# A decoder step in one kernel: expert routing in two groups by cards, rows gathered on GpSimd, context loads in two turns, and a new table of turns

## The chip, the cores and the metric

One core of a Trainium2 chip runs the whole kernel. The metric is the device time in microseconds (us) of one execution.

## What is computed

Two decoder layers over x of 16 batches, 256 tokens and 256 features, in float32, with a layer norm in front of every part. The reference, cut:

```python
x = x + _L0_attn_ref(_layernorm(x), ...)     # each token sees itself and 8 before it
x = x + _L0_xattn_ref(_layernorm(x), ctx, ctx, mask, ...)   # 77 context rows, 16 heads
x = x + _L0_ffn_ref(_layernorm(x), ...)      # ternary weights, 8-bit activations
x = x + _L1_attn_ref(_layernorm(x), ...)     # linear attention with a running state
x = x + _L1_xattn_ref(_layernorm(x), ctx, ctx, ...)
x = x + _L1_ffn_ref(_layernorm(x), ...)
# _L1_ffn_ref
logits = jnp.einsum('bsh,eh->bse', x, router_w)             # 8 experts
probs = jax.nn.softmax(logits, axis=-1)
weights, indices = jax.lax.top_k(probs, 2)
weights = weights / (weights.sum(axis=-1, keepdims=True) + 1e-06)
gate, up = jnp.split(jnp.einsum('bsh,ehi->bsei', x, w13), 2, axis=-1)
y = jnp.einsum('bsei,eih->bseh', _silu(gate) * up, w2)
return (jnp.take_along_axis(y, indices[..., None], axis=2) * weights[..., None]).sum(axis=2)
```

## The kernel before, in words

**Streams and rounds.** The work of a batch is cut into four streams: A (windowed attention), C0 (cross attention and the ternary FFN), L (linear attention), C1 (second cross attention, then the router). In round `it` stream A works on batch `it`, C0 on `it - 1`, L on `it - 2`, C1 on `it - 3`. Rounds run from -1 to 18; 4 to 14 are a hardware loop, so its order is one for all of them. In round 16 A has ended, in 17 C0 too, in 18 only C1's last batch (15) is left. Each stream's code on each engine is a generator that yields after every step, and a string per engine sets the turns: `ORDER` for all rounds, `FILL` for -1 and 0, `DRAIN` for 18. A small letter is a step of the round's batch (a, b, c, d for A, C0, L, C1), a capital one the head of that stream's next batch (statistics, root, norm, transposes, first projection), `x` a step of the expert tiles, `p` one of the late plan. Each engine runs its own string in order; a step that waits for a semaphore holds up all behind it.

**Routing.** Per batch VectorE takes the logits and works out the two experts, their gates and each token's place among its expert's rows in some 37 small instructions (`route`, L1580 to 1636), with a ScalarE exponential and two small TensorE products between. GpSimd (L566 to 577) then scatters the normalised rows, each with token number and gates appended (`ROW` = 260 numbers), to `sorted_rows` by four indirect DMAs.

**Experts.** The sorted rows are worked off in `NJ` = 71 tiles of 128 rows. `make_plan` (L1664) on VectorE lists for each tile its expert and first row; the first `N_SURE` = 52 tiles are certain before batch 15 is routed. ScalarE's `load` (L816) reads the first row from the plan into a register and fetches the tile in one DMA. TensorE transposes it (`rows_T`, L1227), multiplies (`gate_up` L1239, `inner_T` L1250, `down` L1260), VectorE works out gate and token (`row_gate`, `targets`), ScalarE scales (`y_of`), and GpSimd's `scatter` (L597) adds the 128 rows to `sum_scratch` by an indirect DMA that waits for the one before to land. `N_DRAIN` = 8 tiles run between the steps of round 18, the others in loops behind it. SP writes three padding blocks behind each expert's rows (L474), loads the weights of experts 0 to 3 behind round 15 and of 4 to 7 behind round 17.

**Context.** SP's `load_ctx` (L375) fetches for the head of C0 or C1 the keys (8 DMAs) and values (6 DMAs) of a batch in one turn.

**What holds the turn of a round.** C1's head of the next batch needs L's output `x_out_L` (TensorE L936, VectorE L1370), its statistics (L1357, L1363), the root on GpSimd (`rstd`, L319 to 530), the norm on ScalarE (L639), and then TensorE's transposes (L921). GpSimd's string puts `D` (C1's head) behind the last `d`, which is the four scatters:

```python
    "Pool": "bdddbccbadbdDBCA",
```

## Time and profile before

| | us |
|---|---|
| median of 3 runs (lowest, highest) | 1881.24 (1878.96, 1881.38) |
| the profiled execution's own time | 1880.68 |
| its span | 1878.8 |

| engine | busy us | share | instructions |
|---|---|---|---|
| TensorE, matmul | 1627.8 | 87% | 9842 |
| VectorE | 1016.7 | 54% | 2911 |
| ScalarE | 771.9 | 41% | 1786 |
| GpSimd | 548.2 | 29% | 839 |

Busy times are of instructions that compute; a line with a small q behind the engine (SPq, ACTq) is of its queue of DMA issues. A number in brackets behind a timeline's line is how long the engine was idle before it, and what released it. PEclk is the mean clock that TensorE was granted, as a share of full speed.

### The profile page before, as it was taken

The page shows a single profiled execution, that of the slowest core. Times are in us where ns is not written, and L with a number is a line of the kernel's source. Part 1 is how long each engine was busy: PE and PEld are TensorE (multiplying, and loading weights), DVE is VectorE, ACT ScalarE, POOL GpSimd, SP SyncE. Part 2 cuts the span into 40 slices and gives each one's busy share as a digit, 9 for nine tenths or more (in the row PEclk, how much of TensorE's full clock was granted, in tenths as well). Part 3 has the DMA queues.
Part 4 walks back from the last instruction along what each step waited for, and adds up shares of the span by engine and source line. Part 5 has one row for each costly group of instructions (what it writes and reads, how often), then busy time and mean ns, then how long its engine had stood idle before and what let it go on. Part 6 is the DMA issues. An engine that isn't in the chain of part 4 may idle for free. (4 is left out here: it accounts for less than half of the span.)

```text
span 1878.8 us, 32851 instructions
## 1 busy us (share of the span) xinstructions
PE 1627.8 (87%) x9842; PEld 1237.3 (66%) x9843; DVE 1016.7 (54%) x2911; ACT 771.9 (41%) x1786; POOL 548.2 (29%) x839
## 2 busy tenths in 40 slices
PE   3778898988989989889898898987869999999995
PEld 3656676866768768677686776855545556665563
DVE  1145576766767667685676866755354333333331
ACT  2334364463644636446265363533313233333331
POOL 2012224133242332422424324232112322222222
PEclk9878898999989999999899998988669999999998
DMA  5310111111101111011111111130061222222224
GB/s 172 81 34 17 20 22 23 27 31 29 22 21 29 27 29 22 21 40 16 29 22 26 35 15 30 26 147 21 8 224 35 51 42 45 44 43 42 45 45 109
DMA packets 201768, 82.96 MB, mean 44 GB/s; under 512 B 158212, under 2 KB 196596, under 8 KB 199924
## 3 DMA queue, kind: packets, MB, share of 16 engines
q1 hardware_dynamic: 173248, 49.96, 11.7%
q0 software_dynamic: 13296, 17.83, 5.5%
q10 hardware_dynamic: 15172, 14.50, 2.7%
q8 instruction: 28, 0.46, 0.1%
q14 instruction: 24, 0.20, 0.0%
HBM read 47.64 MB, written 38.80 MB: 46 GB/s over the span
## 5 line engine op out<-in xcount | busy, mean ns | idle before, releaser
L1239 PE MATMUL ps<-w_experts,hT 128*128 x568 | 263.4, 606 | 5.3 <-issue 2.6
L561 POOL TENSOR_TENSOR s_C<-s_C,small_C 128x616 f32<-128x616 f32 x64 | 84.7, 1324 | 413.1 <-DVE small_C L1438 413.1
L1239 PEld LDWEIGHTS ps<-w_experts,hT 128*128 128x128 f32 x568 | 103.2, 192 | 115.5 <-issue 115.3
L1710 DVE SCALAR_TENSOR_TENSOR th<-th,ps 128x512 f32<-128x512 f32 x71 | 48.8, 688 | 208.0 <-ACT th L839 208.0
L1036 PEld LDWEIGHTS ps<-vmain_C,pT_C 128*128 128x128 f32 x1024 | 132.8, 198 | 26.5 <-ACT pT_C L721 16.0
L1036 PE MATMUL ps<-vmain_C,pT_C 128*128 128x34 f32 x1024 | 136.3, 279 | 11.6 <-ACT pT_C L721 11.5
L1260 PE MATMUL ps<-w_experts,innerT 128*128 x568 | 136.1, 383 | 1.3 <-ACT innerT L853 0.8
L713 ACT ACTIVATE s_C<-s_C 128x512 f32<-128x512 f32 x128 | 80.9, 632 | 112.7 <-DVE s_C L1442 49.9
L606 POOL DMA_INDIRECT sum_scratch<-y,to x71 | 110.5, 1556 | 35.7 <-issue 35.7
L1260 PEld LDWEIGHTS ps<-w_experts,innerT 128*128 128x128 f32 x568 | 103.5, 192 | 13.6 <-issue 2.2
L1433 DVE TENSOR_TENSOR s_C<-ps,tab 128x616 f32<-128x616 f32 x32 | 25.6, 800 | 157.9 <-PE ps L1021 156.4
L921 PE MATMUL ps<-tab,h_C 128*128 128x128 f32 x192 | 42.7, 364 | 76.3 <-ACT h_C L639 76.3
L319 POOL TENSOR_TENSOR small_C<-tab 128x1 f32<-128x1 f32 x80 | 18.0, 225 | 305.7 <-DVE posi_C L1632 177.7
L928 PE MATMUL ps<-hT_C,w 128*128 128x256 f32 x256 | 96.0, 539 | 12.8 <-ACT hT_C L647 12.7
L1021 PE MATMUL ps<-kbd_C,qT_C 64*128 64x308 f32 x512 | 99.2, 476 | 7.6 <-DVE o_C L1455 3.1
L983 PE MATMUL ps<-pT_A,vw_A 128*128 128x96 f32 (+2 forms) x704 | 93.1, 294 | 9.2 <-DVE pT_A L1404 9.2
L604 POOL TENSOR_TENSOR ticks<-tab 128x1 f32<-128x1 f32 x71 | 13.1, 184 | 299.8 <-ACT y L846 294.3
L539 POOL TENSOR_TENSOR s_A<-s_A,small_A 128x1408 f32<-128x1408 f32 x16 | 41.0, 2562 | 197.3 <-DVE small_A L1400 197.3
L983 PEld LDWEIGHTS ps<-pT_A,vw_A 128*128 128x128 f32 x704 | 90.2, 209 | 12.7 <-issue 12.4
L720 ACT ACTIVATE pT_C<-ps 128x512 f32<-128x512 f32 x128 | 76.4, 597 | 47.8 <-PE ps L1030 47.5
L846 ACT ACTIVATE y<-ps,gate 128x256 f32<-128x256 f32 x71 | 33.7, 474 | 146.0 <-PE ps L1260 74.2
L928 PEld LDWEIGHTS ps<-hT_C,w 128*128 128x128 f32 x256 | 66.6, 274 | 35.0 <-ACT hT_C L647 22.9
(270 smaller groups left out, 3749.7 us busy)
## 6 DMA issues: line engine op xcount, KB each, us to landing
hin<-sorted_rows ACTq DMA_DIRECT2D x71, 130.0 KB, 2.1
w_experts<-in_w SPq DMA_DIRECT2D x8, 1024.0 KB, 10.5
vw_A<-v_scratch SPq DMA_DIRECT2D x256, 22.0 KB, 1.8
w<-in_proj SPq DMA_DIRECT2D x4, 1024.0 KB, 8.6
x_A<-in_x SPq DMA_DIRECT2D x16, 256.0 KB, 3.0
v_scratch<-v_A SPq DMA_DIRECT2D x16, 256.0 KB, 2.2
kbd_C<-keys_of_context SPq DMA_DIRECT2D x256, 9.6 KB, 1.6
sum_scratch<-x_out_C SPq DMA_DIRECT2D x16, 256.0 KB, 2.2
```

What stands on the lines that cost most here:

```text
L561: pool.tensor_tensor(t["s"][:, u % 2], t["s"][:, u % 2], mx.unsqueeze(2).broadcast_to([P, HH, SC]), ALU.subtract).then_inc(s["shift_p"], 1)
L606: pool.indirect_dma_start(acc_dram[0:rows, :], bass.IndirectOffsetOnAxis(ap=to[:, q:q + 1], axis=0), y[:, q], None, compute_op=ALU.add).th ...
L713: act.activation(pairs[:, :, 0:P], pairs[:, :, 0:P], ACT.Exp, scale=DH ** -0.5)
L720: act.activation(t["pT"][:, 0:NP4 * P], t["ps"][:, 0, :], ACT.Copy)
L921: last = pe.transpose(t["ps"][:, bank, kk * S + tile * P:kk * S + tile * P + P], src[:, tile, kk * P:(kk + 1) * P], ident)
L928: last = pe.matmul(t["ps"][:, bank, at:at + S], w[:, mat, k, half * P:(half + 1) * P], t["hT"][:, k, :], start=(k == 0), stop=(k == KD - 1))
L983: return pe.matmul(dst, t["vw"][:, j, half * P:(half + 1) * P], pT[:, j + 1 - n_j:j + 1, half, :, RADIUS:RADIUS + n_q], start=True, stop=True)
L1021: last = pe.matmul(t["ps"][:, g, 0:HG * SC], t["qT"][rows, half, tile * P:(tile + 1) * P], t["kbd"][rows, half], start=True, stop=True)
L1036: pe.matmul(o[:, r * 2 * DV:(r + 1) * 2 * DV], t["pT"][:, r * P:(r + 1) * P], t["vmain"][:, half * NP4 + r], start=(r == 0), stop=False, s ...
L1239: last = pe.matmul(gu[:, q, g], hT[:, q, k], w13(e, k, g), start=(k == 0), stop=(k == KD - 1))
L1260: last = pe.matmul(psY[:, q], innerT[:, q, c], w2(e, c), start=(c == 0), stop=(c == NC - 1))
L1710: dve.scalar_tensor_tensor(th[:, q], th[:, q], 1.0, gu[:, q, 0], ALU.add, ALU.mult).then_inc(gated_done, 1)
```

## The change

It does these things:

- `route` leaves the rounds. C1's lane ends with a copy of the logits to SBUF (VectorE L1537) and a store of the normalised rows, in token order and without columns added, to `rows` (SP L452).
- Routing is done for groups of batches: 0 to 11 in rounds 16 and 17 (`route_group(0)`, turns `r` of the new table `ROUTE`), 12 to 15 as `p` turns of round 18. The same steps run over 24 and 8 token tiles at once. Places come from a running sum over tiles.
- What is scattered is a card of two numbers per token and expert, the token and its gate (`scatter_cards`, GpSimd L644: 48 indirect DMAs for group 0, 16 for group 1). SP then loads the cards of every tile (`load_cards`, L477: 40 and 31 DMAs, each at a row read from the plan).
- GpSimd gathers the rows of tile j + 4 by the tokens on the cards, in front of the scatter-add of tile j (`gather`, L615). The gate is read from the card; `load`, `row_gate` and `targets` go. The first four gathers stand in front.
- `N_SURE` is 40 instead of 52, `N_DRAIN` 14 instead of 8.
- Keys and values are loaded in two turns (`load_keys`, `load_values`), and all tables of turns are new.

```diff
-N_SURE = ((2 * (B - 1) * S - E * (P - 1)) // P) // 2 * 2
+GROUPS = ((0, B - 4), (B - 4, B))
+N_SURE = ((2 * GROUPS[0][1] * S - E * (P - 1)) // P) // 2 * 2
-N_DRAIN = 8
-N_EARLY = 8
+N_DRAIN = 14
...
@@ sync @@
-                        load_ctx(t, i, n)
+                        load_keys(t, i, n)
+                        yield
+                        load_values(t, i, n)
                         yield
...
+                        after(sp, t, "norm", n, 2)
+                        sp.dma_start(rows_dram[bass.ds(n * S, S), :].rearrange("(t p) c -> p t c", p=P), t["h6"][:, :, :]) \
+                          .then_inc(t["sem"]["rows_out"], 16)
+                        yield
...
+            def load_cards(i):
+                lo, n = ((0, N_SURE), (N_SURE, N_LATE))[i]
+                with sp.Fori(lo, lo + n) as j:
+                    row = sp.value_load(plan[0:1, 1, bass.ds(j, 1)], min_val=0, max_val=E * CAP)
+                    sp.dma_start(cards[:, bass.ds(j, 1)].rearrange("p o c -> p (o c)"), cards_dram[bass.ds(row, P), :]) \
+                      .then_inc(cards_in[i], 16)
+
             def other_weights():
+                sp.wait_ge(plan_step, PLAN_SURE)
+                sp.wait_ge(carded, 16 * N_CARDS[0])
+                load_cards(0)
                 for e in range(E // 2):
                     announce(e)
...
+            def last_cards():
+                sp.wait_ge(pads_ready, N_PADS)
+                sp.wait_ge(carded, 16 * sum(N_CARDS))
+                for e in range(E + 1):
+                    row = E * CAP if e == E else sp.value_load(row_now[0:1, e:e + 1], min_val=0, max_val=E * CAP)
+                    sp.dma_start(cards_dram[bass.ds(row, P), :], pads[:, :]).then_inc(padded, 16)
+                sp.wait_ge(plan_step, PLAN_SURE + PLAN_LATE)
+                sp.wait_ge(padded, 16 * (E + 1))
+                load_cards(1)
@@ gpsimd @@
-                        for e in range(2):
-                            for tile in range(TB):
-                                pool.indirect_dma_start(
-                                    hs_dram[:, :], bass.IndirectOffsetOnAxis(ap=t["posi"][:, e, tile:tile + 1], axis=0),
-                                    t["h6"][:, tile, :], None).then_inc(s["sorted"], 16)
-                        yield
...
+            def gather(j, q):
+                if j < N_SURE:
+                    pool.wait_ge(cards_in[0], 16 * N_SURE)
+                else:
+                    pool.wait_ge(cards_in[1], 16 * N_LATE)
+                if j >= 2:
+                    pool.wait_ge(hT_ps, j - 1)
+                rows = GROUPS[0][1] * S if j < N_SURE else B * S + P
+                pool.indirect_dma_start(hin[:, q], None, rows_dram[0:rows, :],
+                                        bass.IndirectOffsetOnAxis(ap=cards[:, j, 0:1], axis=0)).then_inc(h_in[q], 16)
...
+            def scatter_cards(i):
+                n = N_CARDS[i] // 2
+                pool.wait_ge(placed, i + 1)
+                for tile in range(n):
+                    for k in range(2):
+                        pool.indirect_dma_start(cards_dram[:, :], bass.IndirectOffsetOnAxis(ap=card_at[:, k, tile:tile + 1], axis=0),
+                                                card[:, tile, k, :], None).then_inc(carded, 16)
+                    yield
...
             def tiles():
-                after(pool, tC1, "stored", B - 1, 0)
+                after(pool, tC1, "rows_out", GROUPS[0][1], 0)
+                after(pool, tC1, "stored", GROUPS[0][1], 0)
+                for j in range(4):
+                    gather(j, j % 2)
+                    yield
                 for j in range(N_DRAIN):
+                    gather(j + 4, j % 2)
+                    yield
                     scatter(j, j % 2)
                     yield
...
@@ vector @@
-                        yield from route(t, n, step)
+                        after(dve, t, "r_ps", n, 1)
+                        dve.tensor_copy(logits[:, bass.ds(n, 1)].rearrange("p o c -> p (o c)"), t["ps"][:, 1, 0:TB * E]) \
+                           .then_inc(s["logits"], 1)
+                        yield
...
 DRAIN = {
-    "Pool": "dddxdxxxdxxxx",
+    "Pool": "dxdxdxxxxxxxdxxxxxxxxxxxxxxxxxxxxxppppppppxx",
```

**Order, TensorE at the turn of a round.** The end of the loop's round, from L's output on; a row says line, instruction, what it waits for. First before, then with the change.

```order
L921 MATMUL ps<-tab,o_L 128x128 [waits o_sb_L]
L936 MATMUL ps<-w,oT_L 128x256 [waits oT_L]
L936 MATMUL ps<-w,oT_A 128x256 [waits oT_A]
L1077 MATMUL ps<-identb,hq_C 128x128 [waits norm_C0]
L1084 MATMUL ps<-ternT,hTb_C 128x256 [waits hT_C0]
L921 MATMUL ps<-tab,h_C 128x128 [waits norm_C1,pos_C1]
L928 MATMUL ps<-hT_C,w 128x256 [waits hT_C1]
L921 MATMUL ps<-tab,h_C 128x128 [waits norm_C0,x_out_C0]
L921 MATMUL ps<-tab,h_L 128x128 [waits norm_L]
L928 MATMUL ps<-hT_C,w 128x256 [waits hT_C0]
```

```order
L968 MATMUL ps<-tab,o_L 128x128 [waits o_sb_L]
L968 MATMUL ps<-tab,h_C 128x128 [waits norm_C1]
L1123 MATMUL ps<-identb,hq_C 128x128 [waits norm_C0]
L983 MATMUL ps<-w,oT_L 128x256 [waits oT_L]
L1141 MATMUL ps<-wr,hT_C 128x8 [waits hT_C1]
L1130 MATMUL ps<-ternT,hTb_C 128x256 [waits hT_C0]
L983 MATMUL ps<-w,oT_A 128x256 [waits oT_A]
L968 MATMUL ps<-tab,h_C 128x128 [waits norm_C1,logits_C1]
L975 MATMUL ps<-hT_C,w 128x256 [waits hT_C1]
L968 MATMUL ps<-tab,h_C 128x128 [waits norm_C0,x_out_C0]
L975 MATMUL ps<-hT_C,w 128x256 [waits hT_C0]
```

Between L's transposes and its projection (`oT_L`) now stand C1's router transposes and the FFN's; behind it the router, the FFN and A's output stand in front of C1's head (`norm_C1`). C0's head projection has moved up to right behind its transposes.

**Order, GpSimd at the start of round 18, with the change.** `x_out_L<-x_out_L,bo` adds a bias, the steps on `s_C` are the shifts of C1's first two units.

```order
L583 TENSOR_TENSOR x_out_L<-x_out_L,bo 128x512 [waits norm_C1]
L624 DMA hin<-rows,cards 128x256 [waits cards_in0,stored_C1,rows_out_C1]
L592 TENSOR_TENSOR s_C<-s_C,small_C 128x616 [waits mx_C1]
L624 DMA hin<-rows,cards 128x256 [waits cards_in0]
L592 TENSOR_TENSOR s_C<-s_C,small_C 128x616 [waits mx_C1]
L624 DMA hin<-rows,cards 128x256 [waits e_hT_ps,cards_in0] x3
```

Before, the two shifts followed the bias with nothing between; the first gather, which waits for the cards of all 40 tiles, now stands in front of the first shift.

**Order, SP at the end of round 17, with the change.**

```order
L452 DMA rows<-h_C 128x2x256 [waits norm_C1]
L386 DMA kbd_C<-keys_of_context 16x2x77 [waits o_ps_C1]
L386 DMA kbd_C<-keys_of_context 16x2x77 x7
L393 DMA vmain_C<-values_of_context 77x8x16
L394 DMA vmain_C<-values_of_context 51x8x16
L397 DMA vtail_C<-values_of_context 26x2x16 x4
L480 UNCONDITIONAL_BRANCH [waits carded,plan_step]
L481 TENSOR_LOAD plan
L482 DMA cards<-sorted_cards 128x2
L480 COMPARE_AND_BRANCH
L463 DMA w_experts<-in_w 128x2048 [waits weights_in0,weights_in1,weights_in2,weights_in3,x_out_L]
```

The loop that loads the cards stands behind the store of batch 14's rows and the context loads of batch 15, and in front of the weights of experts 4 to 7.

## Rows read from the trace of the kernel before

**Rows 1.** Windows: steady rounds, round 17, expert loop; the first line names the columns.

```profile
core 0: us, PE busy (x) PEld busy (x) DVE busy (x) ACT busy (x) POOL busy (x), PEclk, DMA share, GB/s
456.00:1154.00 698.00, 624.30 (x4572) 514.88 (x4572) 482.71 (x1356) 346.63 (x828) 232.63 (x379) 0.95 0.13 25
...
1306.00:1376.00 70.00, 52.95 (x284) 39.19 (x284) 30.72 (x100) 20.96 (x48) 14.94 (x26) 0.67 0.06 15
...
1464.00:1853.00 389.00, 384.18 (x1416) 234.29 (x1416) 125.23 (x387) 124.63 (x257) 112.57 (x129) 1.00 0.27 43
```

**Rows 2.** Timeline, TensorE, one round: start us, us, instructions, [idle before].

```profile
587.42 1.99 PE L936 MATMUL ps<-w,oT_C 128*128 128x256 f32 x8 [0.93 <-ACT oT_C L735]
...
592.52 1.06 PE L1095 MATMUL ps<-wr,hT_C 128*128 128x8 f32 x8 [0.69 <-ACT hT_C L647]
...
604.82 1.99 PE L936 MATMUL ps<-w,oT_L 128*128 128x256 f32 x8 [0.69 <-ACT oT_L L789]
...
609.28 0.61 PE L1084 MATMUL ps<-ternT,hTb_C 128*128 128x256 bf16 x4 [0.52 <-DVE hTb_C L1503]
614.30 0.94 PE L921 MATMUL ps<-tab,h_C 128*128 128x128 f32 x4 [4.41 <-ACT h_C L639]
615.92 3.78 PE L928 MATMUL ps<-hT_C,w 128*128 128x256 f32 x8 [0.69 <-ACT hT_C L647]
```

**Rows 3.** Timelines, same round: VectorE (three lines), then GpSimd.

```profile
593.62 0.17 DVE L1592 COPY small_C<-ps 128x16 f32<-128x16 f32 x1 [1.16 <-PE ps L1095]
...
605.53 0.17 DVE L1632 CAST posi_C<-small_C 128x2 int32<-128x2 f32 x1
...
609.21 0.24 DVE L1363 BATCH_NORM_AGGREGATE small_C<-small_C 128x2 f32<-128x6 f32 x2
...
610.29 0.96 POOL L575 DMA_INDIRECT sorted_rows<-h_C,posi_C  x1 [0.30 <-issue]
611.27 0.31 POOL L319 TENSOR_TENSOR small_C<-tab 128x1 f32<-128x1 f32 x1
```

**Rows 4.** Timeline, SP's queue, same round.

```profile
610.20 0.41 SPq L406 DMA_DIRECT2D x_A<-in_x  x1
```

**Rows 5.** Page, costliest groups (one line); DMA view, landings.

```profile
L606 POOL DMA_INDIRECT sum_scratch<-y,to x71 | 110.5, 1556 | 35.7 <-issue 35.7
...
sum_scratch<-y,to POOLq DMA_INDIRECT x71, 3.8
...
sorted_rows<-h_C,posi_C POOLq DMA_INDIRECT x64, 2.6
```

**Rows 6.** Timeline, SP's queue, round 17: context loads.

```profile
1356.89 4.00 SPq L380 DMA_DIRECT2D kbd_C<-keys_of_context  x8
...
1362.64 3.64 SPq L388 DMA_DIRECT2D vtail_C<-values_of_context  x4
```

**Rows 7.** Source L821, ScalarE's queue in round 18, source L474.

```profile
L821 ACTq TENSOR_LOAD <-plan x71: 274/278/490, 1402.1 to 1834.7; - x71
...
1402.97 1.47 ACTq L822 DMA_DIRECT2D hin<-sorted_rows  x2
...
L474 SPq DMA_DIRECT2D sorted_rows<-pads x9: 372/383/3427, 1384.7 to 1399.4; - x9
```

**Rows 8.** Timelines, rounds 17 and 18: TensorE (three lines), then GpSimd.

```profile
1371.72 3.31 PE L936 MATMUL ps<-w,oT_L 128*128 128x256 f32 x8 [0.69 <-ACT oT_L L789]
...
1407.16 0.69 PE L1227 MATMUL ps<-tab,hin 128*128 128x128 f32 x2
...
1463.69 0.41 PE L1227 MATMUL ps<-tab,hin 128*128 128x128 f32 x2 [3.42 <-ACT innerT L853]
...
1389.74 1.22 POOL L561 TENSOR_TENSOR s_C<-s_C,small_C 128x616 f32<-128x616 f32 x1 [7.60 <-DVE small_C L1438]
```

**Rows 9.** Chain that ended last: two tiles apart.

```profile
1799.79 3.69 PE ps L1239 x8
...
1811.81 3.69 PE ps L1239 x8
```

More of the change, by code:

```diff
@@ L319, in carry, with run @@
             eng.tensor_tensor(t["small"][:, col:col + 1], table("row"), table("row"), ALU.add)
-        def run(eng, engine, stages, it, context, tiles, late):
+        def run(eng, engine, stages, it, context, route, tiles, late):
             programs = {}
@@ L325, in run @@
                 programs["x"] = context
+            if isinstance(it, int) and it in ROUTE:
+                programs["r"] = route
             if isinstance(it, int) and it == LAST:
@@ L348, in iterate @@
                     between[it]()
-                run(eng, engine, stages, it, context, tiles, late)
+                run(eng, engine, stages, it, context, route, tiles, late)
         programs = ctx.enter_context(ExitStack())
@@ L625, in _ @@
-            scatter(NJ - 1, 0)
+            after(pool, tC1, "rows_out", B, 0)
+            for j in range(N_DRAIN, NJ):
+                if j + 4 < NJ:
+                    gather(j + 4, j % 2)
+                scatter(j, j % 2)
         @block.scalar
@@ L814, in context, with rows_sb @@
                     yield
[L816 to L824 removed]
+            def rows_sb(j, q):
                 act.wait_ge(hT_ps, j + 1)
@@ L1097, in lane @@
                         last.then_inc(s["r_ps"], 1)
-                        yield
-                        after(pe, t, "gates", n, 1)
-                        chosen = t["small"][:, 402:402 + TB * E]
-                        pe.matmul(t["ps"][:, 1, 0:TB * E], table("before"), chosen, start=True, stop=True)
-                        pe.matmul(t["ps"][:, 1, TB * E:2 * TB * E], table("ones"), chosen, start=True, stop=True) \
-                          .then_inc(s["r_ps"], 1)
                         yield
@@ L1276, in tiles, with route_part, route, late @@
                     yield
-            def none():
-                return
-                yield
+            def route_part(i, bank):
+                n = NT if i == 0 else TB * (GROUPS[i][1] - GROUPS[i][0])
+                pe.wait_ge(gates, i + 1)
+                picked = chosen[:, 0:n].rearrange("p t e -> p (t e)")
+                pe.matmul(bank[:, 0:n * E], table("before"), picked, start=True, stop=True)
+                pe.matmul(bank[:, NT * E:(NT + n) * E], table("ones"), picked, start=True, stop=True).then_inc(route_ps, 1)
+                yield
+            def route():
+                after(pe, tA, "x_out", B, 0)
+                yield from route_part(0, tA["ps"][:, 0])
+            def late():
+                after(pe, tC1, "logits", B, 0)
+                yield from route_part(1, tC1["ps"][:, 0])
             iterate(pe, "TensorE", {"A": stage_A, "C0": stage_cross(tC0, 0), "L": stage_L, "C1": stage_cross(tC1, 1)}, context(),
-                    tiles(), none())
+                    route(), tiles(), late())
             def step(j, q):
@@ L1742, in tiles, with route @@
                     yield
-                    row_gate(j + 1, 1 - j % 2)
-                    yield
-                    targets(j, j % 2)
-                    yield
+            def route():
+                dve.memset(pads[:, 1:2], 0).then_inc(pads_ready, 1)
+                dve.tensor_scalar(pads[:, 0:1], table("row"), float(DUMP), None, ALU.add).then_inc(pads_ready, 1)
+                yield from route_group(0, tA["ps"][:, 0])
+                after(dve, tC0, "x_out", B, 0)
+                yield from count_tiles(False)
+                yield from make_plan(0, N_SURE, True)
+                assert done[0] == PLAN_SURE, done
             def late():
+                yield from route_group(1, tC1["ps"][:, 0])
+                dve.tensor_copy(row_now[:, :], next_row[0:1, :]).then_inc(pads_ready, 1)
                 yield from count_tiles(True)
@@ L1755, in _ @@
             iterate(dve, "VectorE", {"A": stage_A, "C0": stage_cross(tC0, 0), "L": stage_L, "C1": stage_cross(tC1, 1)}, context(),
-                    tiles(), late())
+                    route(), tiles(), late())
             def step(j, q):
@@ L1797 @@
 KV_OUTS = 14
-N_DVE_INIT = 14
+N_DVE_INIT = 13
 def arrays_of(i):
```

358 lines of the change are left out of this document (172 added, 186 removed).

## The prediction

> **What bounds the kernel now.** I read the windows by stage first, then one round of the steady loop on TensorE, then VectorE and GpSimd in that round, then the end of the last rounds and the expert loop. In the windows the reader is to see that TensorE is the bound in two very different ways [rows 1]. In the steady rounds (456 to 1154 us, nine rounds of 77.5 us) it is busy 624.3 of 698 us at a mean granted clock of 0.95: 8.2 us a round idle, and some 3.9 us a round lost to the low clock level (0.05 of 77.5). From 1464 us on it is busy 384.2 of 389 us at 1.00, which is the expert loop. Between them round 17 (70 us) ran at 0.67 with TensorE busy 53.0 us: few streams are left there and each waits for its own chain.
>
> Where the 8.2 us of a round go is in one round of TensorE [rows 2]: one wait of 4.41 us for the normalised C1 input (h_C) at the turn of the round, and 0.93, 0.69, 0.69, 0.52 and 0.69 us, each a trip to ScalarE or VectorE for a transposed tile that TensorE asks for at once. After the long wait eight passes of 128x256 take 3.78 us, against 1.99 us for eight of the same shape at 604.82: that is the clock at its lower level (1.2 against 2.4 GHz), 1.8 of the 3.9 us.
>
> VectorE spends the stretch from 593.62 to 605.53 us on 37 small route instructions of about 0.17 us, spaced 0.2 us, with C0's and L's own steps threaded between them [rows 3]. GpSimd then issues four scatters of sorted rows (0.96 us each, 0.30 between), the last at 610.29, and only at 611.27 begins the reciprocal root for C1's input, whose variance VectorE had at 609.45 [rows 3]. So the four scatters hold the 4.41 us wait open by 1.8 us.
>
> **The change, part by part.** *Loop.* Call T the end of L's output projection (604.82 + 1.99 = 606.81). Before, h_C's transposes start at T + 7.5 and TensorE has 3.1 us of work to put in front. After, GpSimd has no scatters there (less 1.8 us), VectorE has one copy of logits in place of the last route steps (some 0.4 us earlier), so they start near T + 5.3. In front of them TensorE now has the router (1.06), C0's FFN (0.6) and A's output projection (2.0, as L's), 3.6 us: the wait falls from 4.4 to about 1.7 us, 2.7 us less. In the new order other streams stand between each transpose and its user, for C1's and C0's output, L's output, the router and the FFN: 0.93 + 0.69 + 0.69 + 0.52 = 2.8 us less. But C0's head projection now stands right behind its own transposes, which gives back 0.7 us. Two route matmuls go, 0.4 us. Of the 3.9 us of low clock I count 1.5 as going, since a wait of 1.7 us plus two short ones stays at the turn. Sum: 2.7 + 2.8 - 0.7 + 0.4 + 1.5 = 6.7; for new waits that an order nobody has run may make I take it as 6.5 us a round. Bounds: 3 us (the waits only move, the clock stays), 8 us (nearly all of the low clock goes). It holds for rounds 3 to 15, 13 of them: **-84.5 us**.
>
> SP's queue is moved too: C1's keys and values now stand behind the load of x, which waits for A's output. That load is issued at T + 3.4 before [rows 4] and near T + 4.4 after; the store of rows (0.4 us, as the load) and eight key loads (4.0 us, [rows 6]) follow, so keys are in by T + 11, and C1's scores come no earlier than T + 13, since A's own chain from that x load ends there. C1's values are done issuing at T + 14.6, C0's at T + 20, and the first product with values comes at about T + 23. Price: nothing, with 2 us of cover for the keys.
>
> *Rounds 16 and 17.* The routing of 12 batches is done once: some 40 VectorE steps, now 128x192 wide; at 0.3 us each (an estimate above the 0.17 of the 16 wide ones) 12 us over two rounds whose VectorE is over 40% idle. GpSimd gets 48 scatters of cards at 1.27 us, as the row scatters [rows 3], 61 us, 22 of them in round 16 and 26 in round 17. Round 17 becomes GpSimd's: from T, 4.1 us to C1's head, 26 x 1.27 = 33, two head chains and three 128x616 and 128x512 steps with their waits, some 20, so that C1's second root ends near T + 59 and the round takes about 64 us against 69. Round 16 gains some 3. Sum **-8 us**; bounds -15 and +8 (scatters in front of the roots of C0 and C1).
>
> *Round 18: the wait for the cards.* Call S the end of L's last projection, 1371.72 + 3.31 = 1375.0 before. SP may start loading cards only behind the store of batch 14's rows and its context loads, which take 9.4 us from 1356.89 to 1366.28 [rows 6]; that store waits for the norm some 3.5 us ahead of S, so it starts near S + 6. It is a loop of 40, each a register load, the address and one DMA. The nearest rows are the expert row loads on ScalarE, of the same instructions: a register load of 0.28 us, and two whole loads in 1.47 us of which the second DMA is 0.35, so 1.12 us a step [rows 7]. 40 x 1.12 + 2.1 us to land: all cards are in at **S + 53**. The bounds: 0.87 us a step (the instructions' own durations alone) with a start at S - 4.6, S + 32; and 1.84 us a step, as SP's own pad loop ran (eight steps from 1384.7 to 1399.4, with far larger transfers), S + 82. The first gather on GpSimd waits for all 40, and in the new table it stands in front of the first two shifts of C1's last batch, which before ran at 1389.74, S + 14.7 [rows 8]. TensorE, having issued two scores, waits for them too: nothing covers the wait.
>
> The Trainium skill, DMA: Bandwidth & Descriptors, section Latency and other measured facts, gives a register load from memory a floor of about 600 ns, which the compiler hides by unrolling four times; this loop is not unrolled. The trace has 278 ns at the median and I go by that; as an estimate by the page's floor each step would be 0.32 us longer, 13 us in all, and the forecast 1841.
>
> From there: gather issue and landing, shift, exponential: first transposes of an expert tile at S + 57.5, against S + 32.2 (1407.16) before [rows 8]: +25.3. C1's units 0 and 1, done under the wait before, now follow it: +3.9. The experts are unchanged on TensorE: two tiles from 1799.79 to 1811.81 us, 6.01 a tile [rows 9]. An old stall of 3.42 us at the hand-over to the loop [rows 8] goes with it: -3.4. The late group makes a new one: 16 card scatters, 20.4 us, stand on GpSimd between the 12th and 13th scatter-add and in front of gather 17; they can start only after tile 13's turn, and gather 17 then lands some 13.5 us after TensorE asks for it: +13.5. Sum **+39.3 us**. In the tile loop itself GpSimd has per tile a gather (between 0.96 and 1.56 us, by the scatter and the scatter-add) beside its scatter-add, which lands 3.8 us after issue [rows 5]; the gather's issue fits in that time. With 0.5 us of issue (35.7 us over 71) and a tick of 0.2 the round trip is 4.5 us, under 6.01: no cost, and a gather has two tiles, 12 us, of lead.
>
> Sum: -84.5 - 8 + 39.3 = -53 against the profiled execution's 1880.7, which is 0.6 under the median: **1828 us**.
>
> **Rivals.** *Cards in time.* If all cards are in by S + 10, C1 runs on at once; first tile transposes come near S + 15, 17 us earlier than before; the last part is then -17 + 3.9 - 3.4 + 13.5 = -3 instead of +39.3, and the time 1785. For it: a table that puts the gather second would fit only this. Against: even 0.47 us a step, as key loads go, is 19 us. 0.15.
>
> *The loop keeps its wait.* The turn of the round still hangs on L's projection, sum, statistics, root, norm; if new waits in the middle eat the rest, the loop gives nothing and the card wait stays: 1880.7 - 8 + 39.3 = 1912, slower. It is slower from a gain under 2.4 us a round on. Against: waits and scatters named above do go. 0.08.
>
> *GpSimd bounds the experts.* If gather and scatter-add go one behind the other to their landing, 2.6 + 3.8 + 0.7 = 7.1 us a tile [rows 5], 1.08 over 6.01, by 71 tiles 77 us: 1905, slower. It decides from 6.8 us a tile. Against: the scatter-add does not wait for the gather's landing. 0.07.
>
> *The change doesn't do what it says*: routing leaves the loop by the order of instructions, so only its effect can fail, which is the second rival.
>
> **How the numbers follow.** Forecast 0.64, the rivals 0.15, 0.08, 0.07; of the 0.06 left, 0.04 lie just on the faster side and 0.02 near no change. The range takes in the first rival with a loop gain of up to 7.5 us a round (1785 - 13, 1772) and, above, SP steps of 1.84 us (+29, 1857) with a little less in the loop: 1872. A measurement of this kernel can tell 0.2%, 4 us, from no change. Faster 0.64 + 0.15 + 0.04 = 0.83, same 0.02, slower 0.15.
>
> **What would show it.** A steady round near 71 us, h_C's wait near 1.7 us; no scatters in it. Round 17 near 64 us with GpSimd busy. In round 18 TensorE idle some 40 us with GpSimd's first gather waiting for cards, SP's card steps 1.1 us apart; one stall of some 13 us near tile 17; 6.0 us a tile. Wrong if the cards are in before the first shift, if the round stays near 77 us, or if a tile takes over 6.3 us.

## The result, and the profile after

| | us |
|---|---|
| with the change, median of 4 runs (lowest, highest) | 1858.42 (1852.68, 1858.82) |
| before, median of 4 runs (lowest, highest) | 1880.65 (1878.96, 1881.38) |
| ratio, 95% interval | 0.9876 (0.9855 to 0.9897) |
| the profiled execution's own time, its span | 1858.82, 1857.0 |

The change makes the kernel 22 us faster, 1.2%, where 53 us were forecast. The time lies inside the range, and the sign is right; the size is not.

The page of the kernel with the change, of its parts 1 and 2 (busy time; TensorE's busy tenths in 40 slices):

```profile
PE 1594.6 (86%) x9786; PEld 1216.5 (66%) x9787; DVE 929.3 (50%) x2136; ACT 764.2 (41%) x1771; POOL 621.0 (33%) x894
...
PE   3787899999999999999999999877149889999995
```

The slices with a 1 and a 4 lie near 1300 to 1390 us: TensorE, busy 90% or more in most others, stands still for most of that time. VectorE has lost 87 us of work (1016.7 before) and GpSimd has gained 73 (548.2 before), neither of which is where the time went.

The windows by stage (nine steady rounds, round 15, round 16, round 17, the start of round 18), to be set beside [rows 1], which names the columns. Rounds 15 to 17 run here from the end of one projection of L's output to the end of the next:

```profile
398.65:1044.00 645.35, 608.93 (x4538) 506.28 (x4538) 444.56 (x1035) 341.59 (x820) 196.63 (x333) 0.95 0.13 24
...
1081.05:1152.61 71.56, 67.51 (x507) 56.19 (x506) 49.40 (x115) 37.95 (x91) 21.84 (x37) 0.95 0.16 30
1152.61:1235.44 82.83, 63.28 (x396) 49.83 (x394) 52.03 (x148) 29.48 (x71) 30.06 (x44) 0.81 0.25 86
1235.44:1298.90 63.46, 43.43 (x279) 31.01 (x277) 34.07 (x86) 20.26 (x47) 46.33 (x56) 0.82 0.07 12
...
1298.90:1373.50 74.60, 8.96 (x35) 5.83 (x34) 5.03 (x11) 4.80 (x11) 7.26 (x10) 0.55 0.15 42
```

Rounds 15 and 16 before:

```profile
1148.74:1231.01 82.27, 74.09 (x509) 61.76 (x509) 53.53 (x151) 38.45 (x92) 25.90 (x43) 0.88 0.15 27
1231.01:1305.94 74.93, 59.14 (x393) 44.27 (x391) 43.80 (x137) 29.62 (x71) 23.47 (x39) 0.87 0.27 99
```

A steady round is now 71.7 us (645.35 / 9) against 77.5. TensorE is busy 67.7 us of it, 4.0 idle, where it was 69.4 and 8.2. Round 15 is 10.7 us shorter, round 16 is 7.9 us longer, round 17 is 5.6 us shorter (69.1 before, to 1375.02), with GpSimd at 46 of 63 us. In the line from 1298.90 on is the loss: in 74.6 us TensorE works 9.

TensorE at the turn of a round (timeline: start us, us, instructions, [idle before]), to be set beside [rows 2]:

```profile
864.01 1.99 PE L983 MATMUL ps<-w,oT_L 128*128 128x256 f32 x8
...
871.63 0.63 PE L968 MATMUL ps<-tab,h_C 128*128 128x128 f32 x4 [2.65 <-ACT h_C L690]
872.94 3.56 PE L975 MATMUL ps<-hT_C,w 128*128 128x256 f32 x8 [0.69 <-ACT hT_C L698]
...
877.63 2.00 PE L975 MATMUL ps<-hT_C,w 128*128 128x256 f32 x8 [0.69 <-ACT hT_C L698]
```

Three waits are left in a round: 2.65, 0.69 and 0.69 us. The last is new, C0's head projection behind its own transposes; the others of [rows 2] are gone. Behind the first wait the eight passes still take 3.56 us, at a granted clock of 0.50 (872.94 to 876.15 us), against 2.00 for the next eight of the same shape at 1.00: the lower clock level has stayed.

The end of round 16: a variance on VectorE, GpSimd's last card scatter in front of its root and the root, TensorE's wait for the norm:

```profile
1224.45 0.24 DVE L1420 BATCH_NORM_AGGREGATE small_C<-small_C 128x2 f32<-128x6 f32 x2
```

```profile
1227.13 1.08 POOL L644 DMA_INDIRECT sorted_cards<-card,card_at  x1 [0.30 <-issue]
1228.23 0.20 POOL L322 TENSOR_TENSOR small_C<-tab 128x1 f32<-128x1 f32 x1
```

```profile
1231.13 1.12 PE L968 MATMUL ps<-tab,h_C 128*128 128x128 f32 x4 [4.22 <-ACT h_C L690]
```

The variance is ready at 1224.69, but four card scatters stand in front of the root, which begins at 1228.23. TensorE waits 4.22 us at a place where a steady round has no wait (h_C's transposes at 863.16).

Rounds 17 and 18, TensorE, then SP's queue, then GpSimd:

```profile
1295.54 3.36 PE L983 MATMUL ps<-w,oT_L 128*128 128x256 f32 x8
...
1369.80 1.09 PE L1076 MATMUL ps<-tab,s_C 128*128 128x128 f32 x4 [56.41 <-ACT rest_C L765]
...
1373.46 0.66 PE L1267 MATMUL ps<-tab,hin 128*128 128x128 f32 x2 [2.36 <-DMA hin<-rows,cards]
```

```profile
1306.17 58.10 SPq L482 DMA_DIRECT2D cards<-sorted_cards  x40
1364.80 0.35 SPq L463 DMA_DIRECT2D w_experts<-in_w  x1
```

```profile
1366.48 1.08 POOL L624 DMA_INDIRECT hin<-rows,cards  x1 [61.00 <-DMA cards<-sorted_cards]
1367.59 1.23 POOL L592 TENSOR_TENSOR s_C<-s_C,small_C 128x616 f32<-128x616 f32 x1
```

S, the end of L's last projection, is 1295.54 + 3.36 = 1298.90. SP's line runs from the first DMA to the end of the last, 58.10 us, 1.45 us a card; with the first register load in front of it (at 1305.1) the 40 steps take 59.2 us, 1.48 us a step. GpSimd has waited 61 us when its first gather goes out at S + 67.6, and the shift behind it, which needed no card, waited with it. The first expert tile comes at S + 74.6, where it came at S + 32.1 before [rows 8].

Where the 22 us come from, by the ends of L's projections and the first expert transposes in the two profiles:

| | before | after | difference |
|---|---|---|---|
| start to the end of round 2 | 220.6 | 218.5 | -2.1 |
| rounds 3 to 15 | 1010.4 | 934.1 | -76.3 |
| rounds 16 and 17, to S | 144.0 | 146.3 | +2.3 |
| from S to the first expert transposes | 32.1 | 74.6 | +42.4 |
| from there to the end of the span | 471.6 | 483.5 | +11.9 |
| sum | 1878.8 | 1857.0 | -21.8 |

The line above the sum holds the late group. TensorE, VectorE, then GpSimd near tile 13 (timelines):

```profile
1483.19 1.08 PE L1290 MATMUL ps<-tab,inner 128*128 128x128 f32 x4 [6.46 <-DVE inner L1782]
...
1500.19 0.44 PE L1267 MATMUL ps<-tab,hin 128*128 128x128 f32 x2 [4.61 <-DMA hin<-rows,cards]
```

```profile
1471.40 0.23 DVE L1694 COPY place<-ps 128x64 f32<-128x64 f32 x1 [2.10 <-PE ps L1324]
...
1480.91 0.18 DVE L1769 CAST plan<-plan_f 1x62 int32<-1x62 f32 x1
```

```profile
1475.76 0.99 POOL L644 DMA_INDIRECT sorted_cards<-card,card_at  x1 [2.76 <-DVE card_at L1706]
...
1494.98 0.96 POOL L644 DMA_INDIRECT sorted_cards<-card,card_at  x1 [0.30 <-issue]
1496.25 0.98 POOL L624 DMA_INDIRECT hin<-rows,cards  x1 [0.30 <-issue]
```

Two stalls, not one. VectorE does its late steps in one row from 1471.40 to 1481.09, and the tile's product waits behind them, 6.46 us. GpSimd's 16 card scatters (1475.76 to 1495.94) stand in front of a gather, 4.61 us more.

### The profile page after: what moved, and what is told of

The parts are those of the page before. It is cut to its first block, busy times and chain, and to the rows that moved or that the text cites. A ratio compares the mean times of both kernels' runs of the same rounds, so it can differ in the third digit from the quotient of the medians.

```text
span 1857.0 us, 31160 instructions
## 1 busy us (share of the span) xinstructions
PE 1594.6 (86%) x9786; PEld 1216.5 (66%) x9787; DVE 929.3 (50%) x2136; ACT 764.2 (41%) x1771; POOL 621.0 (33%) x894
## 4 chain that ended last, share of the span: by engine, by line
PE 70%; issue 10%; POOL 8%; DVE 3%; ACT 3%; SPq 3%; DMA 1%; POOLq 0%; DVEq 0%; ACTq 0%
PE ps L1279 13%; PE ps L975 8%; PE ps L1300 6%; PE ps L1083 6%; PE ps L1068 5%; PE ps L983 5%; PE ps L1014 4%; PE ps L1076 3%; PE ps L1163 3%; PE ps L968 2%; POOL sorted_cards L644 2%; PE ps L1190 2%; PE ps L1085 2%; POOL s_A L570 2%; POOL small_C L558 2%
## 5 line engine op out<-in xcount | busy, mean ns | idle before, releaser
L624 POOL DMA_INDIRECT hin<-rows,cards x71 | 70.9, 999 | 223.6 <-DMA sum_scratch<-y,cards 131.0
L1076 PE MATMUL ps<-tab,s_C 128*128 128x128 f32 x512 | 77.9, 279 | 65.4 <-ACT rest_C L765 59.2
L635 POOL DMA_INDIRECT sum_scratch<-y,cards x71 | 114.0, 1605 | 15.6 <-issue 14.2
L1076 PEld LDWEIGHTS ps<-tab,s_C 128*128 128x128 f32 x512 | 62.7, 149 | 81.5 <-issue 65.3
L1068 PE MATMUL ps<-kbd_C,qT_C 64*128 64x308 f32 x512 | 107.0, 532 | 7.9 <-DVE o_C L1512 5.0
L1030 PE MATMUL ps<-pT_A,vw_A 128*128 128x96 f32 (+2 forms) x704 | 86.2, 285 | 12.7 <-DVE pT_A L1461 9.2
L1030 PEld LDWEIGHTS ps<-pT_A,vw_A 128*128 128x128 f32 x704 | 84.3, 201 | 16.6 <-issue 16.4
L1014 PEld LDWEIGHTS ps<-kg_A,qbd_A 128*128 128x128 f32 x704 | 82.7, 193 | 11.8 <-issue 10.5
```

What stands on the lines that cost most here:

```text
L635: pool.indirect_dma_start(acc_dram[0:rows, :], bass.IndirectOffsetOnAxis(ap=cards[:, j, 0:1], axis=0), y[:, q], None, compute_op=ALU.add). ...
L1014: last = pe.matmul(t["ps"][:, b % 2, u % 8 * 2 * WIN:(u % 8 + 1) * 2 * WIN], t["qbd"][:, half, j].rearrange("p h q -> p (h q)"), t["kg"][: ...
L1030: return pe.matmul(dst, t["vw"][:, j, half * P:(half + 1) * P], pT[:, j + 1 - n_j:j + 1, half, :, RADIUS:RADIUS + n_q], start=True, stop=True)
L1068: last = pe.matmul(t["ps"][:, g, 0:HG * SC], t["qT"][rows, half, tile * P:(tile + 1) * P], t["kbd"][rows, half], start=True, stop=True)
L1076: pe.transpose(t["ps"][:, 0, r * P:(r + 1) * P], flat[:, r, 0:P], ident)
```

## The experiments

The first rounds differ by some us from one execution to the next, without any difference in the code there: S lay at 1286.0 in one of the profiles below and at 1301.4 in another. So I read each profile behind its own S, and the medians by their ratio to the kernel before, run on the same chip beside them (1877.35 to 1878.09 us there, which is why a median over 1880.65 does not give the ratio). "Behind S" is the span less S.

| kernel | median us | ratio to before (95%) | first tile | behind S |
|---|---|---|---|---|
| before | 1880.65 | 1 | S + 32.1 | 503.8 |
| the change | 1858.42 | 0.9876 (0.9855 to 0.9897) | S + 74.6 | 558.1 |
| cards_written_out | 1839.65 | 0.9794 (0.9768 to 0.9820) | S + 59.9 | 546.7 |
| cards_four_at_a_time | 1844.01 | 0.9822 (0.9791 to 0.9853) | S + 59.1 | 543.0 |
| c1_before_tiles | 1840.87 | 0.9804 (0.9778 to 0.9830) | S + 74.4 | 546.8 |
| first_four_cards_apart | 1848.55 | 0.9838 (0.9805 to 0.9870) | S + 18.8 | 546.7 |
| first_four_and_weights_freed | 1825.64 | 0.9734 (0.9713 to 0.9756) | S + 18.7 | 528.5 |
| freed_four_at_a_time | 1813.76 | 0.9660 (0.9632 to 0.9688) | S + 17.7 | 515.9 |
| freed_four_at_a_time_late_spread | 1793.54 | 0.9568 (0.9540 to 0.9597) | S + 17.8 | 496.0 |
| cards_in_three_parts_weights_later | 1782.63 | 0.9496 (0.9469 to 0.9522) | S + 17.7 | 484.6 |
| weights_behind_first_gathers | 1860.3, one run | | S + 72.1 | 557.9 |

**What a card step costs.** Two forms of SP's loop.

```diff
-                with sp.Fori(lo, lo + n) as j:
-                    row = sp.value_load(plan[0:1, 1, bass.ds(j, 1)], min_val=0, max_val=E * CAP)
...
+                for j in range(lo, lo + n):
+                    row = sp.value_load(plan[0:1, 1, j:j + 1], min_val=0, max_val=E * CAP)
+                    sp.dma_start(cards[:, j], cards_dram[bass.ds(row, P), :]).then_inc(cards_in[i], 16)
```

> SP's loop over the cards is written out as 40 (and 31) steps, with no branch; nothing else changes. Theory A, the branch makes the step 1.45 us long instead of the 1.12 us of ScalarE's written-out loads: steps fall to about 1.12 us, the first gather comes near S + 54 instead of S + 67.6 (S is the end of L's last projection), and the time falls by 13 us to about 1845. Theory B, the step is long because each register load is waited for: steps stay at 1.4 us or more and the time at 1856 to 1860.

```diff
+                for j in range(lo, lo + n, 4):
+                    some = range(j, min(j + 4, lo + n))
+                    at = [sp.value_load(plan[0:1, 1, k:k + 1], min_val=0, max_val=E * CAP) for k in some]
+                    for k, row in zip(some, at):
+                        sp.dma_start(cards[:, k], cards_dram[bass.ds(row, P), :]).then_inc(cards_in[i], 16)
```

> Written out as well, but four register loads stand in a row and then the four DMAs that use them. Theory A (only the branch counts): the same as the run without the branch, 1.12 us a step and about 1845. Theory B (the latency of a register load counts, and loads overlap): the step falls to the instructions' own 0.88 us, the 40 cards take 35 us instead of 58, and the time falls by 23 us to about 1836.

SP's queue of cards_written_out, then of cards_four_at_a_time:

```profile
1306.53 43.70 SPq L482 DMA_DIRECT2D cards<-sorted_cards  x40
```

```profile
1307.12 41.35 SPq L484 DMA_DIRECT2D cards<-sorted_cards  x40
```

Counted from the first register load (1305.3 us; 1304.2 with four in a row) to the end of the last DMA, a step is 1.12 us written out and 1.11 with loads four in a row, instead of 1.48: the length of ScalarE's written-out loads, and 14.4 us less for the 40 (58.10 - 43.70). The two medians can't be told apart. Theory B forecast 0.88 us a step from overlapping loads, and falls: nothing was saved by standing them in a row. What the loop adds is 0.36 us a step. Its instructions, by source, in the kernel with the change (duration ns: least, median, most):

```profile
L480 SPq FUSED_REGOPS  x71: 59/64/69, 1305.0 to 1561.4; - x71
L480 SPq ALU_OP  x71: 32/33/36, 1306.6 to 1562.7; - x71
L480 SPq COMPARE_BRANCH  x71: 40/45/53, 1306.7 to 1562.7; - x71
...
L481 SPq TENSOR_LOAD <-plan x71: 262/268/551, 1305.1 to 1561.5; - x71
```

The loop's three own instructions are 0.14 us; another 0.04 us is on the address and the DMA's issue (345 ns against 333); the rest, some 0.18 us, has no record: it lies in the gaps between instructions, the longest of them (0.12 us) behind the branch. The register load is 268 ns in all three kernels.

The prediction gave, as an estimate by the Trainium skill (DMA: Bandwidth & Descriptors, Latency and other measured facts: a floor of about 600 ns for a register load), 0.32 us more a step and 1841. The step by it, 1.44 us, is near the 1.48 measured, but the load is 268 ns here, not 600, and written out the step is 1.12 us with the same load: the nearness is luck. The Trainium skill's Advanced Engine Details and Errata, Control Flow Timing, gives a compare-and-branch about 108 ns; the record here is 45 ns, which is what counts for this loop, and the loop's whole price is 360.

**What stands behind the wait for the cards.** The same turns in another order: in round 18 all of C1's turns first.

```diff
-    "Pool": "dxdxdxxxxxxxdxxxxxxxxxxxxxxxxxxxxxppppppppxx",
+    "Pool": "ddddxxxxxxxxxxxxxxxxxxxxxxxxxxxxxxppppppppxx",
...
-    "TensorE": "dddxdxdxdxdxxdxdxxdxxdxdxxdxxdxxxxxdxdxxxxxxxxxxxxxxxxxxxxxxxxxxxxxxxxxxxxxxxxxxxxxxp",
+    "TensorE": "ddddddddddddddddxxxxxxxxxxxxxxxxxxxxxxxxxxxxxxxxxxxxxxxxxxxxxxxxxxxxxxxxxxxxxxxxxxxxxxp",
```

> In round 18 all turns of C1's last batch stand in front of the expert turns, on every engine; the card loop is as it was. Theory: TensorE's 56 us wait is uncovered only because the first gather stands in front of C1's shifts; with C1's rest done under it the first tile starts where it did, near S + 74, and the C1 work that lay between tiles, some 22 us of TensorE, is gone from behind it: about 1836. Rival, C1 alone is a chain as long as the wait (its units wait for GpSimd, VectorE and ScalarE in turn): it ends after S + 74 and pushes the tiles, and the time stays within 5 us of 1858 or rises.

TensorE:

```profile
1349.91 1.87 PE L1141 MATMUL ps<-wr,hT_C 128*128 128x8 f32 x8 [0.69 <-ACT hT_C L698]
1367.84 0.66 PE L1267 MATMUL ps<-tab,hin 128*128 128x128 f32 x2 [16.06 <-DMA hin<-rows,cards]
```

C1's whole last batch ends at S + 58.4 (1351.78 less 1293.42), 16 us before the first tile, which comes where it came. The rival, C1 as long as the wait, falls. Won are 11.3 us behind S, 0.7% in the ratio, not 22. The C1 work between the tiles was only 12.5 us of TensorE, counted from start to start of the grouped instructions from 1373 to 1417 us of the change, and 1.5 of waits; and the late stall had grown by 2.7 us (6.45 and 7.88 idle against 6.46, 0.53 and 4.61). The mechanism is shown; the size, 22 us, was too large by 8 of them.

**Four cards apart.** The first four cards on a semaphore of their own (one that has done its work by then, hence the 48):

```diff
@@ gather(j, q) @@
-                if j < N_SURE:
-                    pool.wait_ge(cards_in[0], 16 * N_SURE)
+                if j < 4:
+                    pool.wait_ge(pads_out, 48 + 64)
+                elif j < N_SURE:
+                    pool.wait_ge(cards_in[0], 16 * (N_SURE - 4))
...
```

> The cards of tiles 0 to 3 are counted on a semaphore of their own, so the first four gathers don't wait for all 40. Theory: the wait for 40 cards in one count is what costs; the first gather comes near S + 15, four tiles and most of C1 are done before the other 36 cards are in at S + 68, then one stall: some 44 us less, about 1815. Rival, the first tiles only fill the gap and C1 is not ahead by then: 24 us less, about 1834. If the wait doesn't matter: 1858.

TensorE:

```profile
1367.11 3.48 PE L1289 MATMUL ps<-w_experts,hT 128*128 x4 [42.70 <-SPq L469]
```

A miss, and the most useful run. The first tile is transposed at S + 18.8, and then TensorE waits 42.7 us, not for a card but for SP's L469: the signal that the weights of experts 0 to 3, loaded in round 15, are there. It stands on SP behind the card loop (`load_cards(0)`, then `announce(e)`, as in the diff of the change). Two waits lay over one another, and while the cards were late the second could not be seen. So the signal goes in front:

```diff
             def other_weights():
+                for e in range(E // 2):
+                    announce(e)
                 sp.wait_ge(plan_step, PLAN_SURE)
                 sp.wait_ge(carded, 16 * N_CARDS[0])
                 load_cards(0)
-                for e in range(E // 2):
-                    announce(e)
```

> As first_four_cards_apart, and SP tells the engines that the weights of experts 0 to 3 are there before it loads cards, not behind the 40 cards. In that run TensorE waited 42.7 us for this signal. Theory: the card loop held two things, the cards and the weights' signal; with both freed the tiles start near S + 22 instead of S + 74.6, and four tiles and C1's rest last until about S + 72, when the other 36 cards are in: some 50 us less than with the change, about 1805. Rival: tile 4 or a later gather waits long after the four tiles, so that only the four tiles' 24 us are won: about 1830.

TensorE:

```profile
1312.60 0.64 PE L1277 MATMUL ps<-tab,hin 128*128 128x128 f32 x2
...
1367.12 0.69 PE L1277 MATMUL ps<-tab,hin 128*128 128x128 f32 x2 [19.09 <-DMA hin<-rows,cards]
```

29.6 us less behind S (558.1 to 528.5). 1825.64 us is nearer to the rival's 1830 than to the theory's 1805: there are 35 us of turns in the table between the first tile and tile 4, not 50, since part of C1 stands behind tile 4, and then TensorE waits 19.09 us for the other 36 cards. With the loop written out four at a time, and then with the late steps spread:

```diff
-N_DRAIN = 14
+N_DRAIN = 20
-    "Pool": "dxdxdxxxxxxxdxxxxxxxxxxxxxxxxxxxxxppppppppxx",
+    "Pool": "dxdxdxxxxxxxdxxxxxxxxxxxxxxxxxpxxpxxpxxpxxpxxpxxpxxpxxxx",
...
-    "VectorE": "...pppppppppxxxxxxxxxxxxxxxxppppppppppppppppppppppppppppppp"
+    "VectorE": "...pppppppppxxxxppppppppppppppppxxpppppppppppppppxxxxxxxxxxxxxxxxxxxxxx"
```

> As freed_four_at_a_time_late_spread but with the table of the change in round 18, so the late group's steps are in a row again. Theory: the wait for tile 4's gather (19.09 us with the loop of 1.45 us a step) falls to about 7 us and the time to 1811, and the late stall of 6.5 and 5 us is back; between this and the run with the steps spread lie 13 to 18 us, all of it behind tile 10. Rival, spreading gained by other means (20 tiles in the table instead of 14): then the late stall here is small and the difference lies before tile 10.

> As first_four_and_weights_freed, the cards four registers at a time, and the late group's steps spread: 20 tiles in round 18's table instead of 14, VectorE's 31 late steps behind two tiles (16 and 15) instead of in one row, GpSimd's 16 card scatters two to a tile over eight tiles, TensorE's two late products five tiles earlier. Theory: the late group's stall (6.5 and 4.6 us idle and 3 us at the lower clock in the profile of the change) goes, 13 us, beside the 50 us of the first part: about 1790. Rival: GpSimd has no room for two scatters more a tile, tiles lengthen by 2.5 us over eight tiles, 20 us: about 1810, no better than without.

TensorE of freed_four_at_a_time: tile 4, then the late group:

```profile
1356.94 0.69 PE L1272 MATMUL ps<-tab,hin 128*128 128x128 f32 x2 [6.20 <-DMA hin<-rows,cards]
...
1439.12 1.09 PE L1295 MATMUL ps<-tab,inner 128*128 128x128 f32 x4 [6.46 <-DVE inner L1787]
...
1458.68 0.69 PE L1272 MATMUL ps<-tab,hin 128*128 128x128 f32 x2 [5.84 <-DMA hin<-rows,cards]
```

GpSimd of freed_four_at_a_time_late_spread, one tile:

```profile
1403.56 1.61 POOL L638 DMA_INDIRECT sum_scratch<-y,cards  x1 [0.15 <-issue]
1405.48 0.99 POOL L647 DMA_INDIRECT sorted_cards<-card,card_at  x1 [0.30 <-issue]
1406.77 0.96 POOL L647 DMA_INDIRECT sorted_cards<-card,card_at  x1 [0.30 <-PE ps L1272]
1408.04 0.99 POOL L627 DMA_INDIRECT hin<-rows,cards  x1 [0.30 <-issue]
...
1409.42 1.64 POOL L638 DMA_INDIRECT sum_scratch<-y,cards  x1 [0.16 <-issue]
```

The 19.09 us fell to 6.20, as expected (about 7), and 1813.76 stands against 1811. Spread, the late group leaves no wait of TensorE over 0.8 us behind C1's norm: two card scatters fit between two scatter-adds that start 5.86 us apart (1403.56, 1409.42), in the time in which GpSimd otherwise waits for the first to land. The two ratios are 0.0092 apart, some 17 us, within the 13 to 18 expected; the spans behind S of the two profiles differ by 19.9 us. In these all of it lies behind C1's norm: its transposes start at S + 69.1 here and at S + 69.6 with the steps spread, so the rival falls. 12.3 us are the two stalls' idle time. Behind each stall TensorE is at the lower clock level: granted 0.50 from 1439.12 to 1445.53 and from 1458.68 to 1462.62 us, as in the change, where eight products of 128x512 took 5.11 us behind the first stall and 3.60 two tiles earlier. At half the clock these 10.4 us cost some 5.2 (an estimate); about 3 us stay open.

**The cards in three parts.** 4, 12 and 24 cards, the wait before tile 16 being the last, and the weights of experts 4 to 7 held back until six gathers have landed.

```diff
-.then_inc(pads_out if j < 4 else cards_in[i], 16)
+.then_inc(pads_out if j < 4 else consts_in if j < 16 else cards_in[i], 16)
...
                 after(sp, tL, "x_out", B, 0)
+                for q in range(2):
+                    sp.wait_ge(h_in[q], 48)
                 for e in range(E // 2, E):
                     load_weights(e)
```

> As freed_four_at_a_time_late_spread, the 40 cards counted in three parts (4, 12, 24), and SP loads the weights of experts 4 to 7 only once the first six gathers have landed. Theory: the 6.88 us wait for tile 4's gather goes, and a gather no longer lands behind the weights: 7 to 9 us less, about 1785. Rival: another wait, for C1's own chain, takes the 6.88 us: about 1793.

1782.63 us, 0.9496 of before, and behind S 11.4 us under the kernel without it (496.0 and 484.6), where 7 to 9 were expected. The 6.88 us wait for tile 4's gather is gone, and the wait for C1's norm is 0.92 us where it was 2.73; the two halves of the edit were not run apart in this kernel. It is the best version, and beats both kernels of this case.

**The gather beside the weights.** The second half of that edit alone, in the kernel with the change (`h_in[q]` at 16).

> The changed kernel, with the weights of experts 4 to 7 (6 MB, issued by SP right behind the card loop) held until the first two gathers have landed. Theory: in the profile of the change the first gather took 6.84 us from issue to landing because it shares the DMA engines with those weights; it falls to about 3 us, as other gathers, and the first tile comes 4 us earlier after the last card. Rival: 6.8 us is what a first gather takes: unchanged.

GpSimd, TensorE, and the longest waits for a gather on the chain that ended last:

```profile
1368.09 1.08 POOL L626 DMA_INDIRECT hin<-rows,cards  x1 [61.09 <-DMA cards<-sorted_cards]
```

```profile
1372.51 0.63 PE L1269 MATMUL ps<-tab,hin 128*128 128x128 f32 x2
```

```profile
1495.77 6.64 DMA hin<-rows,cards
```

The first tile comes 4.4 us behind the gather's start instead of 7.0 (1366.48 to 1373.46), so its landing, 6.84 us on that chain in the change, was drawn out by the weights. But the time does not fall: 557.9 behind S against 558.1. The late gather took 6.64 us here and 3.90 in the change; what the start won the late stall gave back. One run, no interval; I conclude only that the effect on the first gather is there. Weights are not the only thing that draws a gather out: in c1_before_tiles the gathers from 1476 to 1505 us, behind the 16 late card scatters and with no weights on the way, land in 6.2 us at the median (4.8 to 7.1), those from 1373 to 1470 us in 2.8.

**What the rounds gained, and by which part.** The old table of turns in the steady rounds, the routing's turns taken out:

```diff
-    "SP": "aaBdAdDDB",
-    "Pool": "ddbdbccbabdDBCA",
+    "SP": "aaddDDABB",
+    "Pool": "bdddbccbadbDBCA",
...
-    "TensorE": "dbcdbadcbadbdbacdbadbcdbacabdcbdbcbdbcdbdcdcaacdbcdbaDDBBCA",
+    "TensorE": "dbabdccdbadbdcbdadbadbadbcdcadbcdbdbdbcbbcddaccaccabbDDBCBA",
...
```

> The changed kernel with the old table of turns in the steady rounds (the route's turns taken out; SP loads keys and values in a row, C1 first). Theory: of the 5.8 us that a round lost, the order's part is the short waits for transposed tiles and some of the low clock, about 3.6 us; the routing's leaving keeps 2.2 us. The round is 75.3 us, and the time 43 us more than with the change, about 1897. Rival: routing's steps on VectorE and GpSimd were the whole cost, the order gives nothing: round 71.7, about 1854.

Measured 1898.75, ratio 1.0115 (1.0090 to 1.0140). TensorE at the turn of a round:

```profile
749.69 1.09 PE L968 MATMUL ps<-tab,h_C 128*128 128x128 f32 x4 [2.96 <-ACT h_C L690]
```

A round is 75.1 us (A's stores at 328.05 and 1153.93, 11 rounds apart), forecast 75.3. So of the 5.8 us, 2.4 are the routing's leaving (the wait for h_C falls from 4.41 to 2.96 us by itself) and 3.4 the new order. Without the new order in the rounds the change would have been slower than before by 21 us. Round 16 is 79.1 us here (1194.14 to 1273.26), so of the 7.9 us by which the change makes it longer, 4.2 are there under the old table too and 3.7 come with the new one.

The four scatters of rows in the kernel before, moved behind C1's root:

```diff
-    "Pool": "bdddbccbadbdDBCA",
+    "Pool": "bdddbccbadbDdBCA",
```

> The kernel before, with GpSimd's head of C1 (the reciprocal root) in front of the four scatters of rows in every round, nothing else. Theory: the scatters hold the 4.41 us wait open by 1.8 us; the wait falls to 2.6 us, the round to 75.7, and the time by 23 us to about 1855. Rival, VectorE's variance came just as late and the scatters hold nothing: within 5 us of 1877.

Measured 1917.51, ratio 1.0209 (1.0183 to 1.0235): 40 us slower. GpSimd, then TensorE:

```profile
708.95 0.96 POOL L575 DMA_INDIRECT sorted_rows<-h_C,posi_C  x1 [0.30 <-issue]
709.94 0.20 POOL L319 TENSOR_TENSOR small_C<-tab 128x1 f32<-128x1 f32 x1
```

```profile
705.98 1.08 PE L921 MATMUL ps<-tab,h_C 128*128 128x128 f32 x4 [2.96 <-ACT h_C L639]
...
712.96 0.63 PE L921 MATMUL ps<-tab,h_C 128*128 128x128 f32 x4 [1.43 <-ACT h_C L639]
714.55 0.66 PE L921 MATMUL ps<-tab,h_L 128*128 128x128 f32 x4 [0.95 <-ACT h_L L639]
```

The first half of the theory holds, with a smaller size: the wait falls from 4.41 to 2.96 (2.6 expected), the value that it has with no scatters at all. So the scatters held it open by 1.45 us, not by 1.8. But the scatters now stand in front of C0's and L's roots, and TensorE waits for those, 1.43 and 0.95 us, where it waited for neither; the round is 80.6 us (887.0 / 11, 333.44 to 1220.44). Of the 3.1 us more, this profile shows 1.4 as idle time (102 us idle in the 10.7 rounds of 255 to 1115 us) and the rest as longer products at a granted clock of 0.93. In the steady rounds of the change no scatter stands in front of any of the three heads.

## Why the prediction was wrong

Two terms failed: the wait for the cards in round 18, 17.1 us off, and rounds 16 and 17, 10.3 us off. By its own steps, against the -53 us:

- **Loop, -84.5 forecast, -76.3 measured.** The mechanism holds; the term was sized too large. A steady round gained 5.8 us, not 6.5: over rounds 4 to 14 it is 852.8 us before and 788.9 after. The wait for h_C ends near where it was forecast (T + 5.6 against T + 5.3, T = 866.00), but TensorE had 3.0 us of work in front of it, not 3.6, so 2.65 us stay instead of 1.7. The short waits went and came back as forecast (idle 8.2 to 4.0 in all). Busy time fell by 1.7 us, where 1.9 were counted for the clock and the two route products; the granted clock reads 0.95 in both windows, so these rows don't show how much of it is the clock's. Of the 13 rounds the first, round 3, gained 1.7 us, and round 15 10.7, since before it was the longest of all, 82.3 us at a granted clock of 0.88; what lowered that clock the rows don't show.
- **Rounds 16 and 17, -8 forecast, +2.3 measured.** The sign is wrong. Round 17 came as forecast, 63.5 us (64 forecast, 69.1 before), GpSimd its busiest engine, the card scatters 1.27 us apart. But round 16, which was to gain 3, is 7.9 us longer: TensorE is idle 19.6 us of it instead of 15.8, and its products, at a granted clock of 0.81 instead of 0.87, take 63.3 us instead of 59.1. One wait in it is what the prediction had named for its upper bound, +8: card scatters in front of a root, 4.22 us. The bounds held it; old_order_in_the_rounds splits the 7.9 us by the table of turns, and no run takes it apart further.
- **Round 18, the wait for the cards: +25.3 forecast, +42.4 measured. This is the step that failed most.** The term of its sum that was mis-sized is "1.12 us a step", taken from ScalarE's two written-out loads [rows 7]: a loop on SP is 1.48 us a step, 14.4 us more over 40, and written out it is 1.12. The start was right, the first register load at S + 6.2 where S + 6 was forecast. From the first gather to the first tile it is 7.0 us instead of 4.5, since the weights' transfers, which the card loop had pushed behind it, now met it (4.4 with them held back). The upper bound, 1.84 us a step, held it.
- **The rest of the experts, +14.0 forecast, +11.9 measured.** The size is right and the reason half wrong: the forecast had one stall of 13.5 us for a gather behind 16 card scatters. There are two, and VectorE's late steps make the first. Tiles run at 6.03 us (two from 1766.23 to 1778.29; 6.0 forecast), and GpSimd's gather fits in, so the rival in which it bounds the experts is out.

The terms miss by 8.2 + 10.3 + 17.1 - 2.1 us, and 2.1 us were gained ahead of round 3 that no term counted: 31.4 us in all. The prediction said that nothing covers the wait for the cards, which is so; it did not see that the signal for the weights hung in the same queue behind the same loop, which first_four_cards_apart brought out. It cost the change nothing by itself, but it took most of what a mend of the first cards alone could win: 11.3 us behind S there, 29.6 with both freed. Behind S the change made the kernel 54 us slower (503.8 to 558.1), and rounds 3 to 15 paid for it.

## What to carry to other kernels

A loop that feeds a single count is paid in full before its first user starts: count the first few apart, and look at what else stands on that queue behind the loop, as it becomes the next wait. Price a step from a row of the same form; a written-out pair of loads is not the price of a loop. When an order is changed to free one chain, list every chain that the moved work now stands in front of: before_with_root_first freed one wait of 1.45 us and lost 3.1 us a round.

## What was not expected of the hardware

A loop's turn on SP's queue costs 0.36 us over the same instructions written out, of which its own three instructions are 0.14. An indirect gather of 128 rows lands in 2.8 us at the median (c1_before_tiles, all 71). Beside 6 MB of weights the first one took 6.84 us in the change, and it was 4.4 us to its user with them held back; behind 16 card scatters, with no weights on the way, gathers took 4.8 to 7.1 us.
